# Another order of steps in the second front of a graph network kernel, with the table rows stored by the load queue

## The diff under test

Five things change, all in this stage. VectorE's list begins with `normalise`, and `greatest` comes second with a lag of 4 in place of 3. TensorE's list is `turn` (lag 2), `turn_t` (4), `products` (3) in place of `turn_t`, `products`, `turn`. ScalarE's list begins with the copy of the turned xn. The store of t leaves GpSimd and becomes the last step of SyncE's list, with a lag of 4; its semaphores become ordinary ones. GpSimd's list is left with `root` (lag 1) and `gather` (lag 0), in this order, where it had `gather` before `root`. No instruction's size changes.

```diff
-        t = Slots(st, "t", [P, 2, D], dma="pool")
+        t = Slots(st, "t", [P, 2, D], dma="sp")
...
-                pipeline(sp, (load, 0), (store_x2, 2), (store_xn, 3))
+                
+                def store_t(u):
+                    wait(sp, t_done, u.n + 1, gsp)
+                    t.store(sp, u, d.t1)
+                pipeline(sp, (load, 0), (store_x2, 2), (store_xn, 3), (store_t, 4))
+                t.all_sent(sp)
...
-
-                def store(u):
-                    wait(pool, t_done, u.n + 1, gpool)
-                    t.store(pool, u, d.t1)
-                pipeline(pool, (gather, 0), (lambda u: nm.root(pool, u, gpool), 1), (store, 3))
-                t.all_sent(pool)
+                pipeline(pool, (lambda u: nm.root(pool, u, gpool), 1), (gather, 0))
...
-                pipeline(dve, (greatest, 3), (normalise, 2), (add_experts, 1))
+                pipeline(dve, (normalise, 2), (greatest, 4), (add_experts, 1))
...
-                pipeline(act, (own, 4), (scale, 3), (copy_xnT, 2))
+                pipeline(act, (copy_xnT, 2), (own, 4), (scale, 3))
...
-                pipeline(pe, (turn_t, 4), (products, 3), (turn, 2))
+                pipeline(pe, (turn, 2), (turn_t, 4), (products, 3))
```

## The program it belongs to

```python
# x: after the graph and attention part of layer 0; experts(...): its routed feed-forward part
x2 = x + experts(layernorm(x))
xn = layernorm(x2)                       # d_xn
t  = xn @ L1_gnn_W1                      # times the node's inverse root degree: d_t, the table gathered by edge
key = xn @ W_qk[1] + b                   # only the greatest of each column is wanted here,
kmax = max over all nodes of key         # for the softmax over nodes that comes later
```

## The kernel as it stood

| | us |
|---|---|
| three timed runs | 4552.85, 4551.1, 4556.84 |
| the profiled execution, its own time | 4553.16 |
| its span | 4551.4 |
| its mean granted TensorE clock | 0.816 of full speed |
| GpSimd's first gather of this stage starts | 1912.51 |
| ScalarE's last copy of the stage (L1903) starts, and takes | 2091.04, 0.35 |
| VectorE's next instruction, the maximum over all units (L1946), starts | 2099.51 |

### Its profile

How to read it: one execution, slowest core, us unless ns; L and a number is a source line. 1 busy time by engine, 2 the same in 40 slices (tenths; PEclk the granted TensorE clock), 3 DMA queues, 4 the chain that set the end, 5 groups by cost and what they waited for, 6 DMA issues and landing times. The chain is left out here.

```text
span 4551.4 us, 41362 instructions
## 1 busy us (share of the span) xinstructions
PE 3091.1 (68%) x12930; PEld 2290.4 (50%) x12930; DVE 1831.3 (40%) x3271; ACT 764.9 (17%) x1753; POOL 2613.4 (57%) x2704
## 2 busy tenths in 40 slices
PE   3877777776686257675666666665567777777769
PEld 2655555555545134354545455454445555555547
DVE  3644444444445401143222222322235555555434
ACT  1311111111132011121000000001212222222211
POOL 1377777777601311255777777772077777777701
PEclk9988888888895555597788888886778999999969
DMA  2344444444333133353333333331134444444414
GB/s 67 106 131 128 129 134 130 135 130 121 103 88 103 58 98 112 113 190 110 107 109 109 109 110 109 110 109 55 49 113 124 128 124 123 128 124 128 122 41 146
DMA packets 290099, 507.92 MB, mean 112 GB/s; under 512 B 67710, under 2 KB 189083, under 8 KB 289734
## 3 DMA queue, kind: packets, MB, share of 16 engines
q0 software_dynamic: 127728, 350.94, 26.3%
q1 hardware_dynamic: 162136, 154.13, 10.8%
HBM read 412.70 MB, written 91.87 MB: 111 GB/s over the span
## 5 line engine op out<-in xcount | busy, mean ns | idle before, releaser
L1098 PE MATMUL bank<-g,m 128*128 128x256 f32 (+1 forms) x4704 | 1566.0, 464 | 942.4 <-DMA g<-d_t,src_i 644.0
L1027 POOL DMA_INDIRECT g<-d_t,src_i x1568 | 1559.8, 995 | 674.0 <-issue 674.0
L1098 PEld LDWEIGHTS bank<-g,m 128*128 128x128 f32 x4704 | 948.7, 228 | 1266.7 <-issue 488.6
L1027 POOL DMA_INDIRECT g<-d_xn,src_i x784 | 791.2, 1009 | 256.0 <-issue 256.0
L1049 DVE TENSOR_TENSOR eq<-iota,rel_f 128x1024 bf16<-128x1024 f32 x294 | 358.7, 1220 | 420.5 <-PE bank L1098 370.0
L1052 DVE TENSOR_TENSOR m<-eq,ew_f 128x1024 f32<-128x1024 bf16 x294 | 360.0, 1225 | 10.1
L1033 ACT ACTIVATE s<-bank 128x256 f32<-128x256 f32 (+1 forms) x294 | 112.1, 381 | 1329.1 <-PE bank L1098 882.4
L1062 DVE TENSOR_TENSOR accT<-bank,accT 128x256 f32 x294 | 122.3, 416 | 436.4 <-PE bank L1086 436.2
L1820 POOL DMA_DIRECT2D d_ys<-y x80 | 43.4, 542 | 255.9 <-ACT y L1813 255.9
L1771 PE MATMUL bank<-ident,xt 128*128 128x128 f32 x160 | 56.1, 453 | 168.5 <-DMA xt<-d_xs 167.6
L214 POOL TENSOR_TENSOR rsd<-ved,mhalf 128x2 f32<-128x2 f32 (+1 forms) x25 | 19.4, 776 | 241.8 <-DVE ved L208 241.8
(11 more groups left out here) (364 smaller groups left out, 4555.3 us busy)
## 6 DMA issues: line engine op xcount, KB each, us to landing
g<-d_t,src_i POOLq DMA_INDIRECT x1568, 2.8
side_xn<-d_xn SPq DMA_DIRECT2D x144, 128.0 KB, 2.4
g<-d_xn,src_i POOLq DMA_INDIRECT x784, 2.8
d_x<-x SPq DMA_DIRECT2D x48, 256.0 KB, 2.1
d_sw<-side_lg SPq DMA_DIRECT2D x48, 256.0 KB, 3.7
sw<-d_sw SPq DMA_DIRECT2D x24, 512.0 KB, 3.6
d_xs<-side_zero SPq DMA_DIRECT2D x80, 128.0 KB
xt<-d_xs SPq DMA_DIRECT2D x80, 128.0 KB, 2.1
```

Of the source, the lines that this page charges most:

```text
L1027: pool.indirect_dma_start(g[n % RING][:, u, 0:D], None, table, bass.IndirectOffsetOnAxis(ap=k.src_i[:, t:t + 1], axis=0)).then_inc(gathere ...
L1098: ins = pe.matmul(b[:, 0:GW], m[o][:, u, :], g[r][:, u, :], start=(u == 0), stop=(u == GT - 1 and not count))
```

## Timing with the edit

About level: a run takes 0.27% more time than it did.

The changed kernel takes 4559.48 us (median of 20 runs, 4545.49 to 4568.28); the kernel before takes 4547.17 us beside it (20 runs, 4539.17 to 4556.84). The ratio is 1.0027, with a 95% interval of 1.0019 to 1.0035: slower by 12.3 us, with an interval of about 9 to 16.

A forecast was written before the change was run, and what follows sets the result against it. The prediction took GpSimd's new loop of root, gather, landing, sum and moments to bound the second front at 7.3 us a unit; with a 6.5 us tail the stage ends 6.5 us later, giving 4561 us, range 4549 to 4577.

The forecast's parts named there:

- The product loop's gain is not seen: Second front: GpSimd's new loop, at a period of 7.3 us, hides the gain of about 1.7 us a unit.
- the loop of greatest keys, normalise, turn and products: Second front before the change: a loop through four engines bounds it at 6.60 us a unit; the change cuts it.
- TensorE's busy time, 4.9 us a unit: Second front: TensorE's own work, 55.27 us in 75; by that alone the stage would gain about 1.7 us a unit.
- The period, sized as 4.01 us plus a landing of 3.3: Second front: from sum to next unit's second gather issue 4.01 us, plus 3.3 us landing, a period of 7.3 us.
- The tail, sized as 6.5 us: End of the second front: an estimated 6.5 us after the last sum's start, so the last copy ends near 2098 us.
- The last sum itself: End of the second front: starts at 1917.4 + 24 x 7.3 - 1.3 = 2091.3 us.
- The store of t taken off GpSimd is off the path: Second front: moving t's store off GpSimd was held to be off the path; no size given.
- the sum, +6.5 us in the stage: Second front: the last copy ends near 2098 us against 2091.4 before, 6.5 us later.
- case for a faster kernel: Second front: gathers land in 2.7 us, tail and stores give 5 us or more; period 6.7, time 4543 us; faster 0.13.
- The forecast's lower clock for TensorE: Second front: TensorE, at 4.9 of 7.3 us, might be granted a lower clock, which adds some time; no size given.

## Afterwards

### Why the prediction was right

**The main cause.** The kernel became slower because GpSimd's list puts the gather of unit p behind the root (the variance to the power of -1/2) of unit p-1. The root needs the moments of p-1, these need the sum with the gathered rows of p-1, and so every unit's gather waits for the unit before it to go all the way round. That loop has a period of 7.1 to 7.2 us, and the one it replaces had 6.7 to 6.8. With the gather alone put back ahead of the root the changed kernel took 4494.28 us, 1.14% under the kernel before, with a period of 4.57 us; with the root alone put ahead of the gather in the kernel before, the period became 7.07 us and the stage 7.9 us longer.

**"The product loop's gain is not seen": right, and larger than forecast.** The prediction said that the loop of greatest keys, normalise, turn and products would be cut, and would by itself give about 1.7 us a unit. VectorE's wait for the products fell from 73.2 to 0.6 us in the stage, so it was cut; with the gather's order mended the gain was 2.1 to 2.2 us a unit (4.57 against 6.68 and 6.81). The forecast took TensorE's busy time, 4.9 us a unit, for the floor, and that run went under it.

**The period, sized as 4.01 us plus a landing of 3.3: nearly right.** In the changed kernel the way from the sum to the second gather's issue is 4.07 us, and 3.05 to 3.1 us are left for the landing in the mean period of 7.12 and 7.18 us, against 7.3 forecast. The reason given for a landing above the 2.8 us of before, that the gathers stand directly behind the root and beside the stores, is not borne out. With only the store of t moved to SyncE and the gather still ahead of the root the median was 3.1 us too. With the root put first and t stored by GpSimd it was 2.8 us in both kernels, and yet their periods were 7.07 and 7.11 us. What lifts the mean is single units: of the 23 periods, 16 are 6.7 to 6.9 us in both profiles of the changed kernel and seven are 7.4 to 8.4, and single gathers land as late as 5.7 us. What makes those late is open.

The Trainium skill, "DMA: Bandwidth & Descriptors", section "Anatomy of one DMA — SWDGE (gpsimd) path", gives a DMA on GpSimd's path about 2.0 us plus its bytes over 436 bytes per ns, and has no figure of its own for an indirect gather; for 128 rows of 1 KB that is an estimate of 2.3 us; the traces show 2.7 us at the least and 3.1 in the middle, and the measurement decides. By 2.3 us the period would have been 6.3 us, a faster kernel, so the wrong side. The Trainium skill, "Perfetto Trace Analysis", section "DMA Instruction — SWDGE (GPSIMD)", says that the slice of such an instruction ends when its descriptors are generated, and not when the data has moved. The trace agrees: the second gather's slice is 0.96 us long, and VectorE goes on 2.75 us after its start. A reader who sums slices alone misses 1.8 us of this loop.

**The tail, sized as 6.5 us: wrong, at 12.5 and 11.3 in the two profiles.** From the start of the last sum to the end of the stage's last copy there was more than one unit's way through the engines. The new lists put the turn of unit 24 ahead of the products of unit 23. TensorE waited 3.22 us for that turn, and both units' products still stood behind it; unit 23's took 3.62 and 2.48 us, where the steady stage takes 1.89 us each. The mean granted clock from 2090 to 2107 us was 0.79, against 0.93 from 1930 to 2090. With the root alone put first and the old lists kept on the other engines, TensorE had begun unit 23's products before the last sum, the clock from the last sum to the last copy was 0.95, and the tail was 7.0 us. With the new lists and only the gather put back ahead of the root, at a clock of 1.00, it was 9.7 us. So the 6.5 us come near what the old lists give behind a late gather, and most of the miss belongs to the new lists and part of it to the lower clock. The last sum itself was forecast for 2091.3 us and came at 2091.28 and 2091.5.

**"The store of t taken off GpSimd is off the path": wrong in two ways, one of them found only by a run.** The store was not in the loop, but it held up the end of the stage: with it as GpSimd's last work there the other engines idled 8.1 to 9.6 us behind the last copy in four profiles, and 3.5 to 3.8 us in the four in which SyncE stored t. What fills that time is not shown. This saved 4.6 us and offset most of the tail's miss, which is why the sum, +6.5 us in the stage, came near the measured +7.9: two misses of opposite sign, and so luck. The forecast had named this saving only in its case for a faster kernel, at 5 us or more; it came, but the period of 6.7 us that the case also needed did not. And with the store left on GpSimd behind root and gather, the kernel with all other parts of the change took 4590.35 us, some 31 us more than with SyncE storing t; only 4.6 us of this lie in the stage and 20 in the edge sums behind it. So the moved store, which alone changes nothing (ratio 1.0001), takes away a loss of some 20 us in those edge sums that the new order brings with it.

**The total.** 4561 us was forecast and 4559.48 measured, with the kernel before at 4547.17 in the same comparison and not at the 4552.85 of the three runs shown. The rise was thus 12.3 us and not 8, and that the total fits within 1.5 us is again luck: the start was 5.7 us lower and the rise 4.3 us larger. In the stage 7.9 us of it are found (mean of two profiles against two, 6.4 to 9.4 by pairs). The rest is not settled: no stretch outside the stage is longer in both of them by more than a few us. A lower clock between the two later edge sums was one candidate; in a second profile of the same program that stretch took 136.4 us in place of 148.4, so it was scatter. The forecast's lower clock for TensorE is there, 0.93 and 0.91 of full speed from 1930 to 2075 us against 0.96 before, but TensorE is not in the loop that sets the period; what the lower clock costs can be seen in the tail alone.

### What to carry to other kernels

Before steps are reordered on an engine that issues loads, ask what each issue newly stands behind: a load for unit p behind a step that needs unit p-1's data turns a prefetch into a round trip, and the period is then issue plus landing plus compute. Here it was 7.07 us with the other engines' old lists and 7.12 to 7.18 with their new ones. A wait that vanishes from a trace (73.2 to 0.6 us here) is no gain if another takes its place; look for the next closed chain and add up its rows, with the landing and not the slice of each DMA. The last store of a stage can hold up the next one: 8.1 us behind the last copy with one issuer here, 3.5 with another. And change such lists one engine at a time: here four engines' new order was worth 55 us, and the fifth's took all of it and 12 us more.

### What the hardware showed that was not expected

In the edge sums, far behind the stage, the same 784 gathers took a mean of 977 to 984 ns to issue in six profiles and 1006 to 1008 ns in the two kernels in which GpSimd's list in the changed stage was root, gather, store; this is 20 us of time in a stage that no kernel changed. The times agree with it (4587.61 and 4590.35 us, over 6 and 4 runs). The timeline of GpSimd in such a kernel, the one with only the root put first, shows what differs: single gathers of up to 2 us among those of 0.95.

```profile
2503.42 0.95 POOL L1027 DMA_INDIRECT g<-d_t,src_i  x1 [0.30 <-issue]
2504.68 1.97 POOL L1027 DMA_INDIRECT g<-d_t,src_i  x1 [0.30 <-issue]
```

Of the 784, 29 took over 1.6 us in each of those two kernels, and 2 to 8 in the other six profiles, where most of the some 50 gathers over 1.1 us come at a regular distance of 16 and near 1.4 us. The short time is not the usual one: in the first layer's edge sums, ahead of any change, the mean is 1007 to 1013 ns in all eight profiles, with 20 to 26 gathers over 1.6 us. In the second of the two later edge sums it is 1000 to 1008 ns in the six profiles, and 1017 and 1011 in the two kernels. So six profiles have a favourable pattern in one stage, and the two kernels lose it. What in the earlier order of GpSimd's work sets this is open; no run was made on it. So a change in one stage can be paid for in another, and a difference of 0.5% is read per stage before it is given a cause.
